# A macaron block with 32 masked experts on one core: logits from transposed inputs, the quantised weight in PSUM, gathers signalled by tile, and eight experts' weights built by GpSimd

### Which function is being tuned?

```
def _L0_ffn_ref(x, weight, scale, expert_masks, router_w):
    logits = jnp.einsum('bsd,ed->bse', x, router_w)      # 32 experts
    probs = jax.nn.softmax(logits, axis=-1)
    top1_w = jnp.max(probs, axis=-1)
    top1_idx = jnp.argmax(probs, axis=-1)
    w_q = jnp.clip(jnp.round(weight / THRESH), -1.0, 1.0)
    w_scaled = w_q * scale[:, None]
...
        y = jnp.einsum('bsi,oi->bso', x, w_scaled * mask_e)
        sel = (top1_idx == e_idx)[..., None]
        out = jnp.where(sel, y * top1_w[..., None], out)
...
x = x + 0.5 * _L0_ffn_ref(_layernorm(x), ...)
x = x + _L0_attn_ref(_layernorm(x), ...)
x = x + 0.5 * _L0_ffn_ref(_layernorm(x), ...)
```

### What was edited?

It does these things in one step:

- x is also passed transposed (`x_T`) and loaded into the buffer `ring`. The first layer's logits are formed from it, by expert, with a router from which the mean over the features is taken out (`r_mid`); they are copied, transposed back to tokens, and chosen from as they are. The inverse deviation is multiplied in later, before the exponential (`scale_logits`). The transposes of the normalised x fall away in the first layer.
- VectorE chooses and numbers all four groups before it takes the statistics of groups 1 to 3; x of these groups is loaded behind the zero fill.
- ScalarE copies the quantised weight to PSUM, where VectorE's builds read it. VectorE builds twelve pairs ahead of the experts; GpSimd builds the last four pairs after its scatters. Seven of the eight mask loads are issued without a wait, and the eighth after the zero fill.
- Each gather has its own semaphore, and additions and statistics go on tile by tile; the first inverse deviation of the memory is behind seven gathers instead of eight.
- The last results of each layer are sent in two halves.

```diff
 TILES_PER_GROUP = 4
+GROUPS = 4
 CHUNK = 4
 BODY = 2 * CHUNK
-AHEAD = 16
+AHEAD = 24
 FLAG_TURN = 11
...
-def macaron_block(nc, x, att_w, bias, weight_T, scale, masks_T, router_T, out):
+def macaron_block(nc, x, x_T, att_w, bias, weight_T, scale, masks_T, router_T, out):
     B, S, D = x.shape
...
     J = TILES_PER_GROUP
-    GROUPS = TILES // J
     GT = J * P
...
+        xT = ring[:, :, :].rearrange("p t d -> p (t d)").rearrange("p (g k t) -> p g k t", g=GROUPS, k=KC)
         xf = sb("xf", [P, TILES, D])
...
         RT = psum("RT")
+        W_Q, R_SUM = PJ[0], RT[:, 0:E]
...
                 b = c % 2
-                sp.wait_ge(y_out, PAIRS * L + HALF * (c + 1))
-                sp.dma_start(ys_tiles[:, c * CHUNK:(c + 1) * CHUNK, :],
-                             ys[:, b * CHUNK:(b + 1) * CHUNK, :]).then_inc(y_sent[b], 16)
+                parts = 2 if c == CHUNKS - 1 else 1
+                n = CHUNK // parts
+                for h in range(parts):
+                    sp.wait_ge(y_out, PAIRS * L + HALF * c + n // 2 * (h + 1))
+                    sp.dma_start(ys_tiles[:, c * CHUNK + h * n:c * CHUNK + (h + 1) * n, :],
+                                 ys[:, b * CHUNK + h * n:b * CHUNK + (h + 1) * n, :]).then_inc(y_sent[b], 16)
...
+            sp.dma_start(rT[:, :, :], router_T).then_inc(r_in, 16)
+            for g in range(GROUPS):
+                sp.dma_start(xT[:, g], x_T[:, g]).then_inc(xT_in[g], 16)
             load_x(0)
-            sp.dma_start(rT[:, :, :], router_T).then_inc(r_in, 16)
-            load_x(1)
             sp.dma_start(w_nat[:, :, :], weight_T).then_inc(w_in, 16)
-            sp.dma_start(bias_in[:, :], bias).then_inc(b_in, 16)
             sp.wait_ge(fill_done, 1)
...
                 sp.dma_start(xs_fill[:, c], w_mask[:, E - CHUNK:E].rearrange("p e k d -> p (e k d)")).then_inc(filled, 16)
-                if c < 2:
-                    load_x(2 + c)
+            for g in range(1, GROUPS):
+                load_x(g)
+            sp.dma_start(bias_in[:, :], bias).then_inc(b_in, 16)
             sp.dma_start(scale_b[:, :], scale.partition_broadcast(P)).then_inc(scale_in, 16)
-            for c in range(CHUNKS - 2):
+            for c in range(CHUNKS - 1):
                 load_masks(c)
+            sp.wait_ge(filled, 16 * FILLS)
+            load_masks(CHUNKS - 1)
             sp.wait_ge(scattered, 16 * TILES)
...
             load_rows(0, 1)
-            sp.wait_ge(filled, 16 * FILLS)
-            load_masks(CHUNKS - 2)
-            load_masks(CHUNKS - 1)
             sp.dma_start(w_raw, att_w).then_inc(att_in, 16)
...
-            def take(g):
-                for t in range(g * J, (g + 1) * J):
-                    take_tile(t, taken[t // 2])
+            def take(first, end):
+                for t in range(first, end):
+                    take_tile(t, taken[t])
...
                 for b in range(2):
-                    pool.wait_ge(y_sent[b], sent(L, CHUNKS // 2))
+                    pool.wait_ge(y_sent[b], sent(L, b, CHUNKS // 2 + b))
...
                 scatter(0, g)
+            pool.wait_ge(quant_done, 1)
+            for u in range(AHEAD // 2, PAIRS):
+                pool.wait_ge(mask_tested, u // HALF + 1)
+                pool.tensor_tensor(w_exp[:, pair(u)].rearrange("p e k o -> p e (k o)"),
+                                   w_mask[:, pair(u)].rearrange("p e k o -> p e (k o)"),
+                                   w_qT[:, :, :].rearrange("p k o -> p (k o)").unsqueeze(1).to_broadcast([P, 2, KC * D]),
+                                   ALU.mult).then_inc(w_ready_pool, 1)
             all_sent(0)
...
             QA = 2 * GROUPS
-            take(0)
-            take(1)
+            take(0, 7)
             inv_std("A", 0, QA)
-            take(2)
+            take(7, 12)
             inv_std("A", 1, QA + 1)
-            take(3)
+            take(12, TILES)
             for i in range(GROUPS + 3):
...
             def exponentials(L, groups):
-                act.wait_ge(lg_read, (J + 1) * (GROUPS * L + groups.stop // J))
+                if L == 0:
+                    act.wait_ge(lm_scaled, 1)
+                else:
+                    act.wait_ge(lg_read, (J + 1) * (GROUPS * L + groups.stop // J))
                 act.activation(lm[:, groups, :], lm[:, groups, :], ACT.Exp).then_inc(exp_done, 1)
...
+            def copy_logits_T(g):
+                act.wait_ge(xt_full, g + 1)
+                if g > 1:
+                    act.wait_ge(lg_ready, g - 1)
+                act.copy(lgT[:, g % 2, :], XT[g % 2][0:E, :]).then_inc(xt_out, 1)
+            copy_logits_T(0)
+            copy_logits_T(1)
+            act.wait_ge(quant_done, 1)
+            act.copy(W_Q[:, :], w_qT[:, :, :].rearrange("p k o -> p (k o)")).then_inc(w_q_done, 1)
             normalise_ffn(0, 0)
-            normalise_ffn(0, 1)
-            copy_T_ffn(0, 0)
-            normalise_ffn(0, 2)
-            copy_T_ffn(0, 1)
-            normalise_ffn(0, 3)
-            copy_T_ffn(0, 2)
-            copy_T_ffn(0, 3)
+            copy_logits_T(2)
+            copy_logits_T(3)
+            for g in range(1, GROUPS):
+                normalise_ffn(0, g)
             for c in range(AHEAD // CHUNK):
...
+            def scale_logits():
+                dve.wait_ge(ln["F"]["rstd"], GROUPS)
+                dve.wait_ge(lg_read, (J + 1) * GROUPS)
+                dve.tensor_tensor(lm[:, :, :], lm[:, :, :], rstd[:, 0:GROUPS, :].rearrange("p g j -> p (g j)").unsqueeze(2)
+                                  .to_broadcast([P, TILES, E]), ALU.mult).then_inc(lm_scaled, 1)
...
                                   w_mask[:, pair(u)].rearrange("p e k o -> p e (k o)"),
-                                  w_qT[:, :, :].rearrange("p k o -> p (k o)").unsqueeze(1).to_broadcast([P, 2, KC * D]),
-                                  ALU.mult).then_inc(w_ready, 1)
+                                  W_Q[:, :].unsqueeze(1).to_broadcast([P, 2, KC * D]), ALU.mult).then_inc(w_ready, 1)
...
                     scale_results(L, q)
-                    if L == 0 and AHEAD // 2 + q < PAIRS:
-                        build_weights(AHEAD // 2 + q)
                     if L == 0 and q == FLAG_TURN - 2:
...
-            def add_ffn(L, g, done):
+            def add_ffn(L, t, done):
                 dve.wait_ge(half_done, 1 + GROUPS * L)
-                for j in range(J):
-                    t = g * J + j
-                    if j % 2 == 0:
-                        dve.wait_ge(taken[t // 2], 2 * 16 * (L + 1))
-                    dve.scalar_tensor_tensor(out=xt[:, t, :], in0=yt[:, t, :], scalar=half_w[:, t:t + 1],
-                                             in1=xt[:, t, :], op0=ALU.mult, op1=ALU.add).then_inc(done, 1)
-            def add_and_norm_mem(g):
-                add_ffn(0, g, x1_done)
-                dve.wait_ge(x1_done, J * (g + 1))
-                norm_stats("A", g, 2 * GROUPS + g, g)
+                dve.wait_ge(taken[t], 16 * (L + 1))
+                dve.scalar_tensor_tensor(out=xt[:, t, :], in0=yt[:, t, :], scalar=half_w[:, t:t + 1],
+                                         in1=xt[:, t, :], op0=ALU.mult, op1=ALU.add).then_inc(done, 1)
+            def add_and_norm_mem(g, first=0):
+                s, n, q = ln["A"], g, 2 * GROUPS + g
+                for j in range(J + 1):
+                    if first <= j < J:
+                        add_ffn(0, g * J + j, x1_done)
+                    if j > 0:
+                        dve.wait_ge(x1_done, g * J + j)
+                        dve.bn_stats(stats[:, q, j - 1, :], xt[:, g * J + j - 1, :]).then_inc(s["stats"], 1)
+                norm_sums("A", n, q)
...
-            for g in range(GROUPS):
-                dve.wait_ge(x_in[g], 16)
-                norm_stats("F", g, g, g)
-                if g > 0:
-                    norm_bias("F", g - 1, g - 1)
...
+            dve.wait_ge(r_summed, 1)
+            dve.scalar_tensor_tensor(out=r_mid[:, :, :], in0=R_SUM.unsqueeze(1).to_broadcast([P, KC, E]), scalar=-1.0 / D,
+                                     in1=rT[:, :, :], op0=ALU.mult, op1=ALU.add).then_inc(r_mid_done, 1)
             dve.wait_ge(w_in, 16)
             dve.tensor_scalar(w_qT[:, :, :], w_nat[:, :, :], -THRESH / 2, None, ALU.is_lt).then_inc(low_done, 1)
-            norm_bias("F", GROUPS - 1, GROUPS - 1)
             dve.wait_ge(low_done, 1)
...
                                      op0=ALU.is_gt, op1=ALU.subtract).then_inc(quant_done, 1)
-            dve.wait_ge(b_in, 16)
-            dve.tensor_scalar(half_b[:, :], bias_in[:, :], 0.5, None, ALU.mult).then_inc(bias_ready, 1)
             dve.wait_ge(consts_done, 3)
...
                 number(0, g)
-            dve.wait_ge(quant_done, 1)
+                if g == 0:
+                    dve.wait_ge(x_in[g], 16)
+                    norm_stats("F", g, g, g)
+                if g == 1:
+                    norm_bias("F", 0, 0)
+            for g in range(1, GROUPS):
+                dve.wait_ge(x_in[g], 16)
```

(101 more changed lines are left out.)

### Where does the old version spend its time?

The page is one execution under the profiler, slowest core; times in us unless marked ns, Lnnn a source line. Parts: engine busy times, 40 slices in busy tenths (PEclk is TensorE's granted clock), DMA queues, the critical chain, the costliest instruction groups (busy, mean ns, idle before and its releaser), DMA issues. The chain is left out here.

```text
span 272.0 us, 3046 instructions
## 1 busy us (share of the span) xinstructions
PE 157.4 (58%) x970; PEld 137.9 (51%) x970; DVE 165.1 (61%) x417; ACT 90.5 (33%) x151; POOL 91.8 (34%) x93
## 2 busy tenths in 40 slices
PE   0349991068777500399899999588407887730000
PEld 0149980058667400288688878586306786620000
DVE  6454549529996636688998989573503746631322
ACT  1374293045732210455648453414001322200000
POOL 2232767400000047882305055517620000006771
PEclk9999999999999955579999999895555979985555
DMA  6999972199688413230000001002235568742664
GB/s 182 410 422 380 422 292 80 60 411 374 199 241 280 158 49 104 80 83 13 2 0 0 4 0 59 19 2 98 78 113 176 168 201 251 234 154 67 204 194 153
DMA packets 26722, 43.64 MB, mean 160 GB/s; under 512 B 2256, under 2 KB 22864, under 8 KB 25040
## 3 DMA queue, kind: packets, MB, share of 16 engines
q1 hardware_dynamic: 23632, 35.03, 36.8%
q0 software_dynamic: 3072, 8.39, 9.8%
HBM read 24.55 MB, written 18.87 MB: 160 GB/s over the span
## 5 line engine op out<-in xcount | busy, mean ns | idle before, releaser
L331 POOL DMA_INDIRECT ring<-results_by_expert,row x32 | 33.0, 1030 | 102.2 <-issue 102.2
L327 POOL DMA_INDIRECT rows_by_expert<-xf,row x32 | 34.9, 1091 | 23.7 <-issue 14.3
L897 PE MATMUL XT<-ident,ring 128*128 128x128 f32 x128 | 23.4, 318 | 33.1 <-DMA ring<-rows_by_expert 21.9
L910 PE MATMUL O<-w_exp,load_hi 128*128 128x256 f32 x128 | 38.4, 329 | 4.4 <-DVE load_lo L659 4.1
L464 ACT CAST load_hi<-XT 128x512 fp32r<-128x512 f32 x32 | 18.8, 586 | 66.5 <-PE XT L897 66.5
L659 DVE TENSOR_TENSOR load_lo<-XT,load_hi 128x512 fp32r<-128x512 f32 x32 | 22.0, 688 | 30.7 <-ACT load_hi L464 30.1
L897 PEld LDWEIGHTS XT<-ident,ring 128*128 128x128 f32 x128 | 17.3, 163 | 34.9 <-DMA ring<-rows_by_expert 23.6
L910 PE MATMUL O<-w_exp,load_lo 128*128 128x256 f32 x128 | 34.7, 301 | 0.0
L690 DVE SCALAR_TENSOR_TENSOR xt<-ring,half_w,xt 128x256 f32<-128x256 f32 x32 | 16.0, 546 | 28.3 <-DMA ring<-results_by_expert,row 28.3
L910 PEld LDWEIGHTS O<-w_exp,load_hi 128*128 128x128 f32 x128 | 27.3, 213 | 8.7 <-DVE load_lo L659 8.7
L910 PEld LDWEIGHTS O<-w_exp,load_lo 128*128 128x128 f32 x128 | 27.2, 213 | 0.0
(11 more groups left out here) (110 smaller groups left out, 306.9 us busy)
## 6 DMA issues: line engine op xcount, KB each, us to landing
w_mask<-in_masks_T SPq DMA_DIRECT2D x8, 1024.0 KB, 17.6
ring<-rows_by_expert SPq DMA_DIRECT2D x16, 512.0 KB, 4.8
results_by_expert<-ring SPq DMA_DIRECT2D x16, 512.0 KB, 3.2
rows_by_expert<-w_mask SPq DMA_DIRECT2D x4, 1024.0 KB, 11.2
xt<-in_x SPq DMA_DIRECT2D x4, 512.0 KB, 7.4
out_x<-xt SPq DMA_DIRECT2D x8, 256.0 KB, 2.4
work<-in_att_w SPq DMA_DIRECT2D x1, 1024.0 KB, 10.8
rows_by_expert<-xf,row POOLq DMA_INDIRECT x32, 2.6
```

The costliest lines, as they stand in the source:

```text
L327: pool.indirect_dma_start(xs_dram, bass.IndirectOffsetOnAxis(ap=row[:, t:t + 1], axis=0), xf[:, t, :], None, bounds_check=LAST_ROW, oob_is ...
L331: pool.indirect_dma_start(yt[:, t, :], None, ys_dram, bass.IndirectOffsetOnAxis(ap=row[:, t:t + 1], axis=0), bounds_check=LAST_ROW, oob_is ...
L897: ins = pe.transpose(XT[b][:, at:at + P], xs[:, 2 * m + s, k * P:(k + 1) * P], ident[:, :])
L910: ins = pe.matmul(O[b][:, s * D:(s + 1) * D], part[:, b, (s * KC + k) * P:(s * KC + k + 1) * P], w_exp[:, 2 * q + s, k, :], start=(k == 0 ...
```

### How long did it take before?

| | before |
|---|---|
| median of the runs | 272.74 us (272.72 to 274.79) |
| profiled execution, its own time | 273.77 us |
| span of the profile | 272.0 us |
| TensorE, VectorE, ScalarE, GpSimd busy | 157.4, 165.1, 90.5, 91.8 us |
| scatters of the first layer issued | 25.36 to 50.90 us |
| first transposes of the first layer's experts | 56.24 us |
| first to last scaling of results, first layer | 60.95 to 92.41 us |
| first to last scaling of results, second layer | 209.87 to 240.47 us |
| gathers of the first layer issued, from | 98.24 us |
| additions of the last gathers | 250.25 to 269.16 us |

### What was expected?

The prediction took GpSimd's sixteen first-layer scatters to hold the experts: plus 5 to 10 us there, minus 6 given back, net minus 1 to plus 4, likeliest plus 2.5. It predicted 275.2 us, range 269 to 281.

### What happened to the run time?

The edit cost 1.5% of the run time.

The changed kernel takes 277.03 us (median; 276.04 to 279.1) against 272.83 before (272.72 to 274.79): the ratio is 1.0149, with a 95% interval of 1.0086 to 1.0211.

What follows compares the result with a forecast made beforehand.

Steps and rivals of the forecast that it cites:

- a loss at the first layer's scatters: GpSimd, first layer: the sixteen scatters end at 56 to 61 us instead of 50.9, plus 5 to 10 us.
- some 6 us given back: Experts, divided sends, group 0's statistics and power, and last additions together give minus 6 us.
- Row numbers would come sooner: First layer, groups every 4.5 to 6 us: last row numbers at 28 to 33 us instead of 42.0.
- scatters would start at 35 to 40.5 us: GpSimd's first scatter, queued behind four inverse deviations, starts at 35 to 40.5 us instead of 25.4.
- Sixteen at 1.28 us each: GpSimd's sixteen first-layer scatters at 1.28 us end at 56 to 61 us instead of 50.9.
- undisturbed scatters: GpSimd, first layer: an undisturbed scatter takes 0.97 us, the next following 0.30 later; beside VectorE's weight builds 1.97.
- the scatters were still slowed: First layer: if builds from PSUM still slow the scatters, the kernel takes 281 us.
- a group's two products: TensorE, first-layer logits: two 512-column float32 products take 2.0 us, up to 3.4 if float32 takes twice as long.
- The experts of the first layer: First layer's experts lose eight VectorE weight builds and the late mask loads, giving back about 2.5 us.
- The divided send: End of each layer's experts: last results sent in halves give back 0.5 us in each layer.
- The earlier power of group 0: Group 0's statistics and power come one gather earlier, giving back about 2 us.
- The last additions by tile: Last additions done by tile give back 0.4 us.

### Why was the prediction right, and which terms were mis-sized?

The forecast was 275.2 us in a range of 269 to 281: 2.5 us slower, made up of a loss at the first layer's scatters and some 6 us given back behind them. Measured were 277.03 us, 4.2 slower. The mechanism of the loss came as forecast; what is given back was put too high.

**The main cause.** The kernel became 4.2 us slower because GpSimd's sixteen first-layer scatters, which bring the rows to their experts, end 8.95 us later, at 59.85 instead of 50.90 us, and the experts cannot start without them. The forecast said this in three steps. Row numbers would come sooner, at 28 to 33 us: they came at 32.25 instead of 42.1. GpSimd's queue keeps all four inverse deviations ahead of its first scatter, and VectorE now takes three groups' statistics behind the last row numbers, so scatters would start at 35 to 40.5 us: they started at 38.98 instead of 25.36. Sixteen at 1.28 us each would end at 56 to 61: they ended at 59.85. The order of the two queues is shown to be the cause. With only group 0's four scatters put ahead of the last three inverse deviations, the changed kernel took 271.7 us, 1.9% less against the same reference (0.9954 / 1.0149), and the experts started 4.91 us sooner. With VectorE's statistics also taken between the groups they started 7.93 of the 8.92 us sooner, and the kernel took 270.0 us, less than before the change.

**What kept the loss from being larger.** The forecast counted on undisturbed scatters beside VectorE's builds of the experts' weights, which now read the quantised weight from PSUM, and named 281 us as the time if the scatters were still slowed. They were not: beside twelve builds every scatter took 0.97 or 0.98 us. With the builds of the changed kernel reading SBUF again, five scatters beside them took 1.97 us, and the kernel 281.9. The kernel before, with the quantised weight put in PSUM and nothing else, took 271.0 us instead of 273.3. So the change holds a gain of some 2 to 5 us, covered by a larger loss. The Trainium skill, page "SBUF — State Buffer", section "Who interferes with whom", says that a VectorE instruction with two SBUF inputs contends with a GpSimd instruction that reads SBUF, and one with at most one SBUF input, outside the two-port modes, does not. The traces agree: a scatter, which takes its row numbers from SBUF, took up to 1.97 us with both inputs of the build in SBUF and 0.97 with one in PSUM.

**Mis-sized terms.** Plus 2.5 us with 6 given back means that 8.5 us were put down for the scatters, of an estimate of 5 to 10. The measured 8.95 is 0.45 more, so most of the 1.7 us by which the forecast fell short lies in what is given back.

- The row numbers came near the end of their range. The forecast put 2.0 us for a group's two products, from the pace of the transposes, and up to 3.4 if a float32 product took twice as long (twice 2.0 would be 4). The lower figure is right where the granted clock was 1.00: 1.90 us. The group that took 3.48 us ran at a granted clock of 0.53. In the kernel whose builds read SBUF again the products in that place took 1.90 us, at 1.00 (a later group's 3.60, at 0.53), and the last row numbers came at 30.88 instead of 32.25 us. The first choice also waited for the weight that VectorE quantises ahead of it, which landed only at 12.3 us.
- The experts of the first layer were to gain 2.5 us and gained 1.5 (31.46 to 29.95 us from first to last scaling). The rows that the forecast named for it, 31.5 against 30.6 us in the second layer, bear out 0.9 and not 2.5. The measured gain is itself uncertain, since that stage lies anywhere from 29.2 to 30.9 us in the changed kernel and its five variants. Taking the builds off VectorE entirely was not needed for it: with four of them left between the experts the stage took 29.17 us. Whether the gain belongs to having fewer builds there or to the earlier mask loads, the runs do not show.
- The divided send was to give 0.5 us in each layer and gave 0.8 in the second and nothing in the first: the first gather starts sooner there, but runs into VectorE's subtraction of the low part of the memory's weights and ends when that lets it, 107.19 us with and 107.12 without the division.
- The earlier power of group 0 was to give 2 us and gave 2.75: the norm's bias came 4.69 us late where the second gather was 7.44 late.
- The last additions by tile were to give 0.4, and gave 0.1.

**The sum.** In the profiles: 8.92 at the first scaling, minus 1.51 for the experts, minus 2.75 for group 0, plus 0.37 on the way through the memory and small shifts, minus 0.77 and 0.10 at the end: plus 4.2 us, the difference of the medians. This leaves out the second layer's experts, which took 28.57 us from first to last scaling in the profile after and 30.60 in the one before; with them the two profiles differ by only 2.1 us at the last addition. The forecast had no such term, and whether those 2.0 us belong to the change is open, so that the sum without them equals the difference of the medians may be chance. On one chip the stage took 28.6 to 28.7 us in three variants of the changed kernel, and 31.1 in the kernel before with the weight in PSUM. On another it took 30.1 and 30.7 us in two more variants, with no profile of the kernel before to set beside them. In three of the four longer ones the granted clock fell a second time within the stage (to 0.78 over 219.87 to 224.87 us in the kernel before), and in the four short ones it did not. Which of the two brought the other about is not shown; TensorE's idle time in the stage ends on row loads.

### What carries over to other kernels?

When work is brought forward, look at the queue of the engine that must use it: an in-order queue starts at its latest predecessor, here at four powers of 1 us each, of which the last needed data that the same change had moved back. Before GpSimd's scatters and gathers are put beside VectorE, look for tensor-tensor operations with both inputs in SBUF, and try one input in PSUM. Take a term of a sum from the rows that it names: here a gain of 2.5 us was put down beside two stages that differ by 0.9. Measure the parts of a combined change apart: here one part was worth 2.3 us alone, and the order of another cost more than that.

### What did the runs show of the hardware that was not expected?

A gather's issue waited almost exactly for the end of a VectorE subtraction with both inputs in SBUF: it took about 1.0 us plus the time that it overlapped (1.56 us for 0.60 of overlap, 1.51 for 0.58, 2.30 for 1.37, 2.35 for 1.40; the subtraction took 2.29 in all). So bringing its start forward bought nothing. The scatters beside weight builds with both inputs in SBUF did the same: all ten that began inside a build, in two profiles, ended 0.92 or 0.93 us behind the start of the next build, and a scatter that a build overtook, begun 0.37 us ahead of it, took its usual 0.97. So 1.97 us is not the pace of a slowed scatter: it is a wait for what was left of the build, and then nearly the usual 0.97. It comes out the same each time because 1.97 and the 0.30 us to the next scatter make two builds of 1.14, so that each scatter begins at the same place in a build.

The experts' start-up was the same after both idle times of TensorE: from the first transposes to the first scaling it took 4.70 us after 32.9 us of idle time and at a granted clock of 0.50 (1.2 GHz), and 4.70 before the change, after 14.1 us and at a granted 1.00 (2.4 GHz). These are the five microseconds from the first transposes on, first before and then after the change (read like the stretches further up: length, busy times of the engines, granted clock, DMA share, GB/s):

```profile
56.00:61.00 5.00, 4.14 (x18) 3.74 (x19) 1.44 (x3) 3.07 (x4) 0.00 (x0) 1.00 1.05 418
```

```profile
65.00:70.00 5.00, 4.21 (x18) 3.81 (x19) 1.51 (x3) 3.07 (x4) 0.19 (x1) 0.50 0.95 350
```

The same 18 transposes and products kept TensorE busy for 4.14 and 4.21 us, and a product of 256 columns took 0.41 us in both (0.28 later in the stage). So the lower granted clock in the records is no part of the loss here. At the row numbers it was: the products of one group took 3.48 us at a granted clock of 0.53, and 1.90 at 1.00.
